# Reordering the first edge pass of a graph network kernel: source one-hots, adjacency banks, wide sums

## What was changed

`near_cells` for a piece moves from behind `far_cells` one step ahead to the end of VectorE's step, two pieces ahead; in the order of VectorE's queue it comes just before `far_cells` where it came just behind. The adjacency products alternate between banks 4 and 7. The wide sums leave bank 7 for the upper half of the partitions and another range of columns of bank 6, where the plain sums are, and each kind of sum waits until the other's was added up. The wide sums of a block move from steps 2, 4, 6, 9, 11 to 1, 3, 5, 7, 9, and the plain sums from step 8 to step 11.

```diff
--- before.py
+++ after.py
@@ -755,11 +755,11 @@
             AR = len(attr_ring)
             ea_banks = [bank[0]] if first_pass else [bank[0], bank[1]]
             at_plain = [5] if first_pass else [1, 5, 9]
-            at_sums = 8
+            at_sums = 11
             flush = [0, 3, 7, 12] if first_pass else [3, 7, 12]
             add_at = 2 if first_pass else 4
             at_bin = [1, 4, 7, 10]
-            at_aux = [2, 4, 6, 9, 11]
+            at_aux = [1, 3, 5, 7, 9]
             assert len(at_plain) == per and n1 - per * B in (0, 1)
             spare = list(range(per * B, n1))
             pieces = NPC * B
@@ -767,12 +767,12 @@
             payf = [c.rearrange("p (k w) -> p k w", w=PW) for c in pays]
             lo16 = [c.bitcast(B16).rearrange("p (k w) -> p k w", w=2 * PW)[0:SL, :, 2 * D + 1:2 * D + 2] for c in pays]
             binf = [c.rearrange("p (j w) -> p j w", w=PW) for c in pay]
-            spread, adj_sum = [bank[2], bank[1]], bank[4]
+            spread, adj_sum = [bank[2], bank[1]], [bank[4], bank[7]]
             joint = [bank[3]] if first_pass else [bank[3], bank[4]]
             sums = [bank[5]] if first_pass else [bank[5], bank[7]]
             JR, SR = len(joint), len(sums)
             plain_sum = bank[6][0:width, 0:WIN]
-            aux_sum = bank[7][D:P, 0:WIN]
+            aux_sum = bank[6][D:P, WIN:2 * WIN]
             rank_sum = bank[0][:, G * D:G * D + TS]
             stored = bins[0:NBK * SL * TS, :].rearrange("(b p t) w -> b p (t w)", p=SL, t=TS)
 
@@ -932,9 +932,9 @@
                     def adjacency(b, u, i):
 
                         qn, k = NPC * b + i, NPC * u + i
-                        wait(pe, (q["weighed"], qn + 1), (q["far_hot_ready"], qn + 1), (q["adj_out_ready"], qn))
+                        wait(pe, (q["weighed"], qn + 1), (q["far_hot_ready"], qn + 1), (q["adj_out_ready"], qn - 1))
                         for c in range(PC):
-                            last = nc.tensor.matmul(adj_sum[:, c * MW:(c + 1) * MW], turned[k % R][0:SL, c * P:(c + 1) * P],
+                            last = nc.tensor.matmul(adj_sum[k % 2][:, c * MW:(c + 1) * MW], turned[k % R][0:SL, c * P:(c + 1) * P],
                                                     far_hot[k % RR][0:SL, c * MW:(c + 1) * MW], start=True, stop=True)
                         last.then_inc(q["adj_ready"].handle, 1)
 
@@ -968,7 +968,8 @@
                         n = per * b + j
                         s, lap = laps(per, u, it, j, RR)
                         wait(pe, (q["msg_ready"], n + 1), (q["sel_ready"], n + 1),
-                             (q["accumulated"], acc_of(b, j) - (1 if j == 0 else 0)))
+                             (q["accumulated"], acc_of(b, j) - (1 if j == 0 else 0)),
+                             *([(q["auxacc_done"], (GB + per) * (b + 1))] if first_pass and not (isinstance(b, int) and b >= B) else []))
                         for c in range(G):
                             last = nc.tensor.matmul(plain_sum, msg[s % R][:, c, 0:width], sel[s % R][:, c, :],
                                                     start=c == 0, stop=c == G - 1)
@@ -1000,7 +1001,7 @@
                     def aux_event(b, u, it, j):
                         g = (GB + per) * b + j
                         s, lap = laps(GB + per, u, it, j, R)
-                        wait(pe, (s_attr64[s], 16 * lap + 16), (q["auxsel_ready"], g + 1), (q["auxacc_done"], g))
+                        wait(pe, (s_attr64[s], 16 * lap + 16), (q["auxsel_ready"], g + 1), (q["auxacc_done"], g), (q["accumulated"], acc_of(b, 0) - 1))
                         k = (GB + per) * u + j
                         for c in range(G):
                             last = nc.tensor.matmul(aux_sum, attr64[s][:, c * D:(c + 1) * D], aux_sel[k % 2][:, c, :],
@@ -1051,6 +1052,7 @@
                         plain_event(*end, 0)
                     if first_pass:
                         aux_event(*end, 0)
+                        wait(pe, (q["auxacc_done"], NG))
                     plain_sums(*((*end, 0) if spare else plain_before(*end, 0)))
 
                 @block.vector
@@ -1168,8 +1170,6 @@
                             if i == add_at and not (isinstance(b, int) and b == 0):
                                 add_block(*after(b, u, it, -1)[:2])
                             far_cells(qn, s, lap)
-                            if first_pass and not (isinstance(b, int) and qn == pieces - 1):
-                                near_cells(qn + 1, *spot(b, u, it, i, 1))
                             if first_pass and binned_ahead(b):
                                 if i == 0:
                                     split(*ahead[:2])
@@ -1186,6 +1186,8 @@
                             join(qn, k, s)
                             if first_pass:
                                 turned_cells(qn, k, s)
+                                if not (isinstance(b, int) and qn + 2 >= pieces):
+                                    near_cells(qn + 2, *spot(b, u, it, i, 2))
 
                     if first_pass:
                         nc.vector.tensor_tensor(sooner, bc(counts[:, 0:GT], [P, GT, GT], 1), bc(counts[:, 0:GT], [P, GT, GT], 2), ALU.is_lt)
@@ -1194,6 +1196,7 @@
                             place(b, b)
                     if first_pass:
                         near_cells(0, 0, 0, 0, 0)
+                        near_cells(1, 0, 0, 0, 1)
                     over_blocks(body, B)(ve.Fori)
                     end = after(B - 1, (B - 1) % UB, (B - 1) // UB, 1)
                     for n in spare:
@@ -1239,7 +1242,7 @@
                         qn = NPC * b + i
                         s, lap = laps(NPC, u, it, i, R)
                         wait(ac, (q["adj_ready"], qn + 1), (s_kept[s], 16 * lap))
-                        nc.scalar.activation(adj_out[s], adj_sum[:, 0:PC * MW], ACT.Copy).then_inc(q["adj_out_ready"].handle, 1)
+                        nc.scalar.activation(adj_out[s], adj_sum[(NPC * u + i) % 2][:, 0:PC * MW], ACT.Copy).then_inc(q["adj_out_ready"].handle, 1)
                         wait(ac, (q["adj_out_ready"], qn + 1))
                         ac.dma_start(adj[ds(b, 1), :, i * PC * MW:(i + 1) * PC * MW].rearrange("o p f -> (o p) f"), adj_out[s]).then_inc(s_kept[s].handle, 16)
```

## What the kernel has to compute

```python
def sage_conv(x, src, dst, ea, Wl, bl, Wr):             # three of these; the first pass does the first
    msg = relu(x[src] + ea)                             # ea = edge_attr_16 @ emb_ea
    s = segment_sum(msg, dst, N)
    cnt = segment_sum(ones, dst, N)
    return s / maximum(cnt, 1)[:, None] @ Wl + bl + x @ Wr

def gin_layer(x, src, dst, w, W1, W2):                  # two of these, on the weighted adjacency
    return relu(segment_sum(w[:, None] * x[src], dst, N) @ W1.T) @ W2.T

def wide(x, src, dst, W):                               # needs the segment sum of W = edge_attr_64
    return segment_sum(x[dst] * W, dst, N)

x = layernorm(x + sage(x, ...)); x = layernorm(x + gin(x, ...))
x = layernorm(x + wide(x, ...)); x = layernorm(x + gat(x, ...))     # gat: three attention layers
```

## Baseline

| what | before |
|---|---|
| median of 3 runs | 13478.74 us |
| profiled execution, its time | 13497.59 us |
| profiled execution, its span | 13495.8 us |
| 1600 to 2200 us: TensorE busy | 499.69 us of 600 |
| 1600 to 2200 us: VectorE busy | 402.29 us of 600 |
| 1600 to 2200 us: ScalarE busy | 266.08 us of 600 |
| 1600 to 2200 us: GpSimd busy | 333.85 us of 600 |
| 1600 to 2200 us: granted TensorE clock | 0.86 |
| 1600 to 2200 us: DMA share | 0.59 |

### Profiler output for the unedited kernel

The page is one execution under the profiler, slowest core; times in us unless marked ns, Lnnn a source line. Parts: engine busy times, 40 slices in busy tenths (PEclk is TensorE's granted clock), DMA queues, the critical chain, the costliest instruction groups (busy, mean ns, idle before and its releaser), DMA issues. The chain is left out here.

```text
span 13495.8 us, 289114 instructions
## 1 busy us (share of the span) xinstructions
PE 10092.9 (75%) x73051; PEld 8975.7 (67%) x73052; DVE 8093.3 (60%) x22787; ACT 4455.6 (33%) x9519; POOL 8398.1 (62%) x8516
## 2 busy tenths in 40 slices
PE   5888888888999998888856666666666666666665
PEld 4777777776887887888745555545555554555553
DVE  6666666665555555011266666666666666666666
ACT  2444444443222222000033333333333333333333
POOL 5555555552765765535247777747777774777773
PEclk9888888887999999999855555555555555555555
DMA  5555556554666665767523443323344332333432
GB/s 153 184 178 185 181 182 185 180 183 120 189 181 166 188 182 174 254 210 259 172 66 95 95 95 95 95 61 95 94 93 94 95 90 65 94 93 95 95 95 50
DMA packets 1390392, 1840.10 MB, mean 136 GB/s; under 512 B 402713, under 2 KB 1116468, under 8 KB 1388955
## 3 DMA queue, kind: packets, MB, share of 16 engines
q1 hardware_dynamic: 749274, 832.66, 20.3%
q10 hardware_dynamic: 367424, 691.34, 15.8%
q0 software_dynamic: 272384, 301.97, 12.5%
HBM read 1408.99 MB, written 416.01 MB: 135 GB/s over the span
## 5 line engine op out<-in xcount | busy, mean ns | idle before, releaser
L2026 POOL DMA_INDIRECT rows<-gat_table,idx x2457 | 2372.5, 966 | 1311.8 <-issue 748.4
L2026 POOL DMA_INDIRECT Y<-gat_table,idx x2394 | 2313.0, 966 | 729.9 <-issue 729.9
L881 POOL DMA_INDIRECT bins<-scratch,slots x1288 | 1334.1, 1036 | 1270.2 <-DVE slots L1146 421.6
L893 POOL DMA_INDIRECT rows<-node_table,idx x1386 | 1389.8, 1003 | 715.0 <-issue 406.0
L2040 PE MATMUL scores<-ident,rep 128*128 128x128 f32 x2436 | 601.0, 424 | 1202.5 <-ACT rep L2131 940.1
L1236 ACT ACTIVATE xT<-xT 112x256 f32<-112x256 f32 x1456 | 604.3, 415 | 2351.5 <-DVE xT L1074 1867.8
L947 PE MATMUL bank<-xT 112*64 112x120 f32 (+1 forms) x11648 | 1376.5, 280 | 0.0
L2040 PE MATMUL scores<-ident,scratch 128*128 128x128 f32 x2415 | 595.7, 424 | 1016.1 <-ACT scratch L2131 843.7
L947 PEld LDWEIGHTS bank<-xT 112*64 112x64 f32 (+1 forms) x11648 | 1314.1, 147 | 13.8
L2085 PE MATMUL bank<-sel,msg 128*72 128x32 f32 x9702 | 1308.6, 309 | 0.0
L2040 PEld LDWEIGHTS scores<-ident,rep 128*128 128x128 f32 x2436 | 471.7, 222 | 1248.9 <-issue 1248.9
(11 more groups left out here) (249 smaller groups left out, 20461.2 us busy)
## 6 DMA issues: line engine op xcount, KB each, us to landing
work<-in_dst_rows SPq DMA_DIRECT2D x693, 448.0 KB
work<-near_table SPq DMA_DIRECT2D x858, 224.0 KB
xT<-bins ACTq DMA_DIRECT2D x1456, 119.0 KB
adj<-work ACTq DMA_DIRECT2D x598, 240.0 KB
work<-adj ACTq DMA_DIRECT2D x184, 780.0 KB
xT<-adj ACTq DMA_DIRECT2D x184, 780.0 KB, 4.4
near_table<-work SPq DMA_DIRECT2D x598, 224.0 KB
bins<-zeros ACTq DMA_DIRECT2D x46, 1547.0 KB
```

The costliest lines, as they stand in the source:

```text
L881: nc.gpsimd.indirect_dma_start(bins, bass.IndirectOffsetOnAxis(slots[u % 2][:, r * G + j:r * G + j + 1], 0), binf[r][:, j, :], None).then_ ...
L893: nc.gpsimd.indirect_dma_start(rows[s][:, k, 0:D], None, table, bass.IndirectOffsetOnAxis(idx[s][:, k:k + 1], 0)).then_inc(s_rows[s].handl ...
L2026: nc.gpsimd.indirect_dma_start(rows[s][:, j, :], None, gat_table, bass.IndirectOffsetOnAxis(idx[s % RR][:, j:j + 1], 0)).then_inc(s_rows[s ...
```

## Timing with the edit

Slower: a run takes 0.61% more time than it did.

The kernel after takes 13558.19 us (median of 8 runs, 13544.93 to 13575.97) beside 13474.76 us for the kernel before (median of 8): a ratio of 1.0061, 95% interval 1.005 to 1.0072. It is 83 us slower, where 155 us faster was forecast.

The account below looks back on a forecast made before the run. TensorE, nearly always busy in the first pass, was taken as the bound, stopping for the adjacency copy, fetches and wide loads. Gains of 110 + 30 + 14, about 155 us, gave 13325 us, range 13220 to 13430 us.

Parts of the forecast that it names:

- The earlier wide sums give 30 us: First pass: wide sums, their loads asked for before the binning, fill TensorE while VectorE works on it; 30 us counted.
- which I don't count: TensorE's clock in the first pass: a shorter idle share may give a little back, left out of the sum.
- The second adjacency bank gives 110 of 147 us: First pass: nearly all 147 us of TensorE's wait for ScalarE's copy goes, some reappears at the join; 110 us counted.
- The order of the one-hots gives 14 us: First pass: one-hot leaves the path from cell sums to binning, selection moves into step 0; net 0.3 us, 14 us in 46 blocks.
- The stop of 4.90 us stays: First pass: TensorE's stop of 4.90 us before the fetch behind the binning of step 0 stays.
- The way to a slower kernel: TensorE only reaches the join sooner; step 0's selection and crowded steps 3, 5, 7 add 1 us a block: 13525 us; slower 0.05.
- a fetch of 1.72 us behind the stop: First pass: fetches right after the 4.90 us stop take 1.72 us, at a lower clock.

## Looking back

### Why the prediction was wrong

The main cause of the slower time is the new steps of the wide sums (1, 3, 5, 7, 9 in place of 2, 4, 6, 9, 11). Moved alone in the kernel before, they cost 349 us; put to even steps (2, 4, 6, 8, 10) in the kernel after, they gave 330 us back and made it 13227.87 us. What they cost is mostly TensorE's clock. Between the kernel after and the one with even steps lie 5.0 us of slower products and 2.1 us of idleness per block of the first pass, times 46 blocks together about 325 us. Against the kernel before, busy time per block went from 55.9 to 58.7 us for the same products, at a granted clock of 0.80 in place of 0.85, while idle time fell from 10.8 to 9.8 us; 1.8 of these 2.8 us are the wide sums' own products.

**The earlier wide sums give 30 us: this is the step that failed.** The argument was that they fill TensorE while VectorE bins, and that their loads are asked for before the binning. They do not fill the stop: in TensorE's program the wide sum of step 1 comes behind the fetch that waits for the binning, and that stop stayed at about 4 us. The load was early indeed, 14.0 us ahead in the mean, but the wide sum runs just behind the stop at 1.2 GHz, 1.6 us in the mean in place of 1.0, and the one of step 3 takes 1.7 us. In step 7 it meets a binning product and the 32 products of the cell sums, its load is the last of three transfers on SyncE's queue and goes out only 4.0 us ahead, and TensorE stops for 2.6 us in the step, after which the adjacency products take 2.1 us (1.4 before) and the cell sums 4.8 us (3.6 before): the step went from 7.6 to 13.0 us. Asking for the wide loads one step earlier gave 125 us back; taking the last two wide sums from steps 7 and 9 to 8 and 10 gave 137 us; taking the first three from 1, 3, 5 to 2, 4, 6 on top of that gave another 194 us. In the kernel before, with its one bank, the same move costs in another way: step 6, without its wide sum, waits 1.65 us for the adjacency copy in place of 0.7, and step 7 behind it runs at half clock (12.3 us in place of 7.6) with hardly any idleness in it. Common to both is a dense step behind a stop. That a stop leads to the low clock is read from the rows, where the slow groups stand behind stops; the cost of the placement itself is measured.

The Trainium skill, TensorE: Matmul & The Clock Gate, section "What's actually happening", states that "the default state is throttled, and activity releases the throttle". The traces agree in so far as the same fetch takes 0.96 us in running work and 1.7 us behind a stop, and a wide sum 1.0 or 1.7 us.

**The clock, "which I don't count".** What a changed clock would give or take was left out as a possible small gift; it is the larger term, and of the other sign: 2.8 us of busy time a block, 129 us in 46 blocks, against 49 us of idleness saved.

**The second adjacency bank gives 110 of 147 us.** Right in mechanism, sized too small in effect. The waits for the copy fell from 3.2 to 1.0 us a block, which is 101 us of waiting; taking the second bank away again from the kernel after cost 183 us, about 130 us of it in slower products and 50 us in idleness. The bank alone does not make a kernel faster than before: with two banks, wide sums in steps 2, 4, 6, 8, 10 and the old order of the one-hots it took 13542.5 us, though that wait was nearly gone (1.3 us in 2400 us).

**The order of the one-hots gives 14 us.** What it gives in the change itself was not measured. Beside wide sums in odd steps and one adjacency bank it is worth, together with the shared bank 6 and the plain sums in step 11, 90 us (13831.59 to 13741.14 us). Beside wide sums in steps 2, 4, 6, 8, 10, where a wide load and a binning load meet in step 10, the order alone is worth 315 us. The sum looked at VectorE's path from the cell sums to the binning. It overlooked that SyncE stores every source one-hot and keeps its loads behind that store. With the old order, TensorE waited 142.0 us in 2400 us for loads, with the new one 69.5 us; in step 10 the wide load went out 0.6 us later in the mean and then took 0.8 us longer to be of use, and the cause of the second part stays open.
The Trainium skill, DMA: Bandwidth & Descriptors, section "Anatomy of one DMA — SWDGE (gpsimd) path", says that a semaphore wait happens on the issuing sequencer before dispatch, not in the DMA engines. The section describes DMAs that GpSimd issues; the trace agrees for SyncE's queue: the store is issued 0.23 us after the one-hot ends, and the two loads 0.62 and 1.29 us behind it.

**The stop of 4.90 us stays.** That held: the mean stop in step 1 went from 4.13 to 3.92 us, and it was 3.7 to 4.4 us in the experiments.

**The way to a slower kernel**, as the forecast described it, was that wide sums crowd into steps 3, 5 and 7 and lengthen each block by 1 us, to 13525 us. The place was right for step 7, and the loss was 1.75 us a block, net of what the other parts gave; the clock was not in that argument. The row that could have weighed it stood in the forecast itself: a fetch of 1.72 us behind the stop. It was read as a leftover, and not as the price per product of whatever would be put behind a stop.

### What to carry to other kernels

Work moved into a gap of TensorE is not free if the gap has just lowered its clock: ask at which clock it will run, and which dense step comes after the gap that it leaves behind. A step's worth is to be read with its load: where an in-order queue stores a result ahead of issuing loads, the moment of that result helps to set when the loads arrive, and a wait removed elsewhere can move TensorE on to them. When a change has several parts, price each alone: here one part cost 330 to 349 us, the second bank was worth 183 us beside it, and the whole change showed as a loss of 83 us. A price holds for the kernel in which it was taken: the 315 us of the one-hot order were measured beside even steps alone.

### What the runs showed that was not expected

The granted clock in the stretch from 400 to 2800 us follows the arrangement of the same products: 0.74 with the wide sums moved alone, 0.80 after, 0.85 before, 0.87 with even steps. These ends are also the slowest and the fastest kernel, 13831.59 and 13227.87 us, but the clock alone does not order them: with the wide loads a step ahead the clock was 0.83 and the kernel still a little faster than before (13433.67 us), with less idle time per block (8.7 us, 10.8 before).

The parts are not additive. The kernel with even steps and the old one-hot order has the second bank and took 13542.5 us, more than the kernel before; with the new order it took 13227.87 us.

The shared bank 6 and the plain sums in step 11 were in the fastest kernel too, so they do not stand in the way of a gain; what they cost or give alone was not measured.

One more thing stays open. With wide sums in steps 1 and 3 (kernel after) steps 1 to 3 hold 5.1 us of idleness, with wide sums in steps 2 and 4 they hold 5.6 us; yet step 3's cell sums take 4.3 us in the first and 3.7 us in the second, and the adjacency products of steps 2 and 3 4.0 against 3.3 us. That it is the clock is read from the rows; why it recovers sooner in the second was not isolated.
